# A block's mixture of experts on one core: where the shared expert's last batch stands, one buffer for each scattered tile, and five ring slots for experts

### What is the reference?

```python
h = _layernorm(x) * (1 + ca) + sa
x = x + ga * _L0_attn_ref(h, ...)          # time mixing and channel mixing (RWKV)
h = _layernorm(x) * (1 + cb) + sb          # "h5" in the kernel, x is "x4"
x = x + gb * _L0_ffn_ref(h, ...)

def _L0_ffn_ref(x, Wsh_up, Wsh_down, Wrt_up, Wrt_down, W_router):
    xt = x.reshape(2048, 512)
    sh_mid = gelu(einsum('th,ehd->ted', xt, Wsh_up))      # 2 shared experts, D = 256
    shared_out = einsum('ted,edh->th', sh_mid, Wsh_down)
    top_v, top_i = top_k(softmax(xt @ W_router), 2)       # 16 routed experts
    gate = sum(one_hot(top_i) * top_v[..., None], axis=1)
    rt_mid = gelu(einsum('th,ehd->ted', xt, Wrt_up))
    return shared_out + einsum('ted,edh->th', rt_mid * gate[:, :, None], Wrt_down)
```

### Which lines change?

The shared expert's first three batches (`SB` = 3) stay ahead of the loop; the fourth follows it. On TensorE `shared_up(3)` and `shared_down(3)` come behind the last slot, on ScalarE `gelu(3)` ahead of the scaling of the gathered tiles, on VectorE four `mid_lo` ahead of the combining of tile 0. For the last four tiles the shared result is added out of its bank in the combining, and `x4_s` is read in place of `base_s`. `h5l` has 16 tiles, laid over memory that is free once the channel mixing ends; its loads come earlier in SP's program, and the scatters wait for no buffer. The experts' ring has five slots apart from the shared expert's two, `bsb` lies over two of them and is loaded when the experts 11 and 12 are done, and the first split waits for all scatters.

```diff
+ERING = RING - BASE
+        h5l = sbuf(overlay, "h5l", [P, NT, H])
+        bsb = sbuf(overlay, "bsb", [P, NT, H])
-        h5l = sbuf(ph3, "h5l", [P, NH5, H])
         def ring_slot(e):
-            return (BASE + e) % RING
+            return BASE + e % ERING
         def load_h5l(t):
+                if t == 0:
+                    sp.wait_ge(s_kk, NB * MF)
+                    sp.wait_ge(s_kv, NB * MF)
+                sp.wait_ge(s_h5st[t % 2], 16 * (t // 2 + 1))
                 if t >= NH5:
-                    sp.wait_ge(s_scat[t % NH5], 32 * (t // NH5))
-                sp.dma_start(h5l[:, t % NH5], h5_s[t]).then_inc(s_h5l[t % NH5], 16)
+                    sp.wait_ge(s_h5l[t % NH5], 16 * (t // NH5))
+                sp.dma_start(h5l[:, t], h5_s[t]).then_inc(s_h5l[t % NH5], 16)
             store_h5T(last)
+            for t in range(4):
+                load_h5l(t)
             store_h5(last + 1)
...
             store_h5T(last + 2)
+            for t in range(4, 10):
+                load_h5l(t)
             store_h5(last + 3)
             store_h5T(last + 3)
+            load_h5r(8)
+            load_h5r(9)
             store_base(0)
             load_x4(2)
-            load_h5r(8)
-            load_h5r(9)
+            for t in range(10, 13):
+                load_h5l(t)
...
-            sp.wait_ge(s_rt, NT)
-            for t in range(3):
-                load_h5l(t)
             store_base(1)
             load_x4(3)
-            for t in range(3, NH5):
+            for t in range(13, NT):
                 load_h5l(t)
# PE
-            for b in range(1, NB):
+            for b in range(1, SB):
                 shared_down(b, [0, 1], first)
                 shared_down(b, [0, 1], rest)
                 shared_down(b, [2, 3], every)
-                if b + 1 < NB:
+                if b + 1 < SB:
                     shared_up(b + 1)
...
             down(r, 0, pairs * 2 + 1, pairs * 2 + 1)
+            for b in range(SB, NB):
+                shared_up(b)
+                shared_down(b, [0, 1], range(KT - 1))
+                shared_down(b, [0, 1], rest)
+                shared_down(b, [2, 3], every)
# DVE
-            for n in range(12, 16):
-                mid_lo(n)
-            for t in range(3 * TT, NT):
-                gb_shared(t)
-                base_add(t)
...
+                if t >= SB * TT:
+                    dve.wait_ge(s_dn, t + 1)
+                    ins = dve.tensor_tensor(g1b[:, t % NG], dn_of(t)[:, :], g1b[:, t % NG], ALU.add)
+                    ins.then_inc(s_gsh, 1)
...
+            mid_lo(12)
+            mid_lo(13)
+            mid_lo(14)
+            mid_lo(15)
+            combine(range(NT))
# ACT
+            gelu(3)
+            scaled(range(NT))
# POOL
                 if n % 2 == 0:
-                    if e + BASE < RING:
-                        pool.wait_ge(s_kk, NB * MF)
-                        pool.wait_ge(s_kv, NB * MF)
-                    elif e < RING:
-                        pool.wait_ge(s_dn, NT)
-                    else:
-                        end = pool.value_load(tend[0:1, e - RING:e - RING + 1], min_val=1, max_val=NS)
-                        pool.wait_ge(s_d4, end)
+                    if n == 0:
+                        for i in range(NH5):
+                            pool.wait_ge(s_scat[i], 32 * h5l_uses(i))
+                    if e >= ERING:
+                        expert_done(e - ERING)
...
+            for i in range(2):
+                expert_done(NE - ERING + i)
+                pool.tensor_tensor(thr[:, i:i + 1], zero[:, 0:1], zero[:, 1:2], ALU.add)
+                for t in range(i * NT // 2, (i + 1) * NT // 2):
+                    pool.dma_start(bsb[:, t], (base_s if t < SB * TT else x4_s)[t]).then_inc(s_bsl, 16)
```

More of the change, by code:

```diff
@@ L41 @@
 NH5 = 6
+SB = 3
+ERING = RING - BASE
 NG = 5
@@ L177, in adaln_block @@
         ph3 = ExitStack()
+        overlay = ExitStack()
+        sbuf(overlay, "ex_w_head5", [P, RING - 2, 2, UNIT], F32R)
+        h5l = sbuf(overlay, "h5l", [P, NT, H])
+        overlay.close()
+        overlay = ExitStack()
+        sbuf(overlay, "ex_w_head3", [P, BASE + 1, 2, UNIT], F32R)
+        bsb = sbuf(overlay, "bsb", [P, NT, H])
+        overlay.close()
         ex_w = sbuf(ph3, "ex_w", [P, RING, 2, UNIT], F32R)
@@ L199, in adaln_block @@
         x4l = sbuf(ph3, "x4l", [P, 2, H])
-        h5l = sbuf(ph3, "h5l", [P, NH5, H])
-        sbuf(ph3, "later_align", [P, 32])
+        sbuf(ph3, "later_align", [P, 6, H])
+        sbuf(ph3, "later_align2", [P, 32])
         later = sbuf(ph3, "later", [P, NE, NT])
@@ L212, in adaln_block @@
         sbuf(ph4, "ex_w4", [P, RING, 2, UNIT], F32R)
-        bsb = sbuf(ph4, "bsb", [P, NT, H])
-        gb2 = sbuf(ph4, "gb2", [P, NB, H])
+        sbuf(ph4, "ht4", [P, 2, KT, T], F32R)
+        sbuf(ph4, "h5r4", [P, 2, T])
         xsT = sbuf(ph4, "xsT", [P, 2, 2, KT, P], F32R)
         mbT = sbuf(ph4, "mbT", [P, 2, 2, 2, P], F32R)
+        mb = sbuf(ph4, "mb", [P, 2, H // 2])
+        sbuf(ph4, "mid0_rest", [P, H])
         ysb = sbuf(ph4, "ysb", [P, 2, H])
-        mb = sbuf(ph4, "mb", [P, 2, H // 2])
-        sbuf(ph4, "g1b_align", [P, H])
+        sbuf(ph4, "mid1_rest", [P, 6, H])
+        xsb = sbuf(ph4, "xsb", [P, 2, H])
+        gb2 = sbuf(ph4, "gb2", [P, NB, H])
         g1b = sbuf(ph4, "g1b", [P, NG, H])
-        xsb = sbuf(ph4, "xsb", [P, 2, H])
         g2b = sbuf(ph4, "g2b", [P, NG, H])
@@ L229, in adaln_block @@
         ps4.close()
+        ps5 = ExitStack()
+        for i in range(2):
+            psum(ps5, f"up5_ps{i}", [P, 512])
+        dn5_ps = [psum(ps5, f"dn5_ps{i}", [P, 512]) for i in range(6)]
+        ps5.close()
         s_const = sem("s_const")
@@ L410, in ring_slot, with mid_of, dn_of @@
         def ring_slot(e):
-            return (BASE + e) % RING
+            return BASE + e % ERING
+        def mid_of(b):
+            return mid[:, (b if b < SB else b - SB) % 2]
+        def dn_of(t):
+            return dn_ps[t % 3] if t < SB * TT else dn5_ps[(t - SB * TT) % 6]
         def ex_free():
@@ L790, in _ @@
                 sp.wait_ge(s_x4st[i], 16 * NT // 2)
-            sp.wait_ge(s_rt, NT)
-            for t in range(3):
-                load_h5l(t)
             store_base(1)
             load_x4(3)
-            for t in range(3, NH5):
+            for t in range(13, NT):
                 load_h5l(t)
-            for t in range(2, NT):
+            for t in range(2, SB * TT):
+                if t == 4:
+                    load_h5r(10)
+                    load_h5r(11)
                 store_base(t)
-                if t + 2 < NT:
+                if t + 2 < SB * TT:
                     load_x4(t + 2)
-                if t % TT == TT - 2 and t + 2 < NT:
+                if t % TT == TT - 2 and t // TT + 1 < SB:
                     load_gb(t // TT + 1)
[L804 to L807, removed]
+                if t == 7:
+                    load_h5r(12)
+                    load_h5r(13)
+                if SB == 3 and t == 8:
+                    load_h5r(14)
+                    load_h5r(15)
             for i in range(NH5):
@@ L828, in _ @@
             for i in range(2):
-                sp.wait_ge(s_basest[i], 16 * NT // 2)
+                sp.wait_ge(s_basest[i], 16 * SB * TT // 2)
             load_xs(2, 0, 1)
@@ L842, in _ @@
             sp.sem_inc(s_end, 1)
+            if SB == 2:
+                load_h5r(14)
+                load_h5r(15)
             for t in range(NT):
@@ L1045, in shared_up @@
                         pe.wait_ge(s_silo, NB * MF)
+                    if m == 0 and b == SB:
+                        pe.wait_ge(s_txhi, pairs * 2 + 2)
+                        pe.wait_ge(s_txlo, pairs * 2 + 2)
                     if n == 0:
@@ L1063, in shared_down @@
                     if 0 in parts:
-                        if t >= 3:
+                        if t == SB * TT:
+                            pe.wait_ge(s_g4, pairs * 2 + 1)
+                            pe.wait_ge(s_tmhi, pairs * 2 + 1)
+                            pe.wait_ge(s_tmlo, pairs * 2 + 1)
+                            pe.wait_ge(s_y4, pairs * 2 + 1 + AHEAD)
+                        if t >= SB * TT:
+                            if t >= SB * TT + 6:
+                                pe.wait_ge(s_gsh, t - 5)
+                        elif t >= 3:
                             pe.wait_ge(s_gsh, t - 2)
@@ L1071, in shared_down @@
                             pe.wait_ge(s_midlo, b * KT + k + 1)
-                        a = [mid[:, b % 2, i, k, j * P:(j + 1) * P] for i in range(2)]
+                        a = [mid_of(b)[:, i, k, j * P:(j + 1) * P] for i in range(2)]
                         w = [ex_w[:, 1, i, k * H:(k + 1) * H] for i in range(2)]
-                        mm = mm3(pe, dn_ps[t % 3][:, :], a, w, k == 0, k == KT - 1)
+                        mm = mm3(pe, dn_of(t)[:, :], a, w, k == 0, k == KT - 1)
                     if KT - 1 in parts:
@@ L1112, in _ @@
```

(70 more changed lines are left out.)

### What does the profiler show before the change?

One profiled execution on the slowest core, in us unless ns is written; L12 is line 12 of the kernel. 1 busy time (PEld: TensorE's weight loads), 2 busy tenths in 40 slices (PEclk: granted clock), 3 DMA queues, 4 the chain that ended last, 5 costly groups with the idle time before them and its releaser, 6 DMA issues.

```text
span 1046.5 us, 13508 instructions
## 1 busy us (share of the span) xinstructions
PE 906.1 (87%) x4254; PEld 725.9 (69%) x4255; DVE 520.4 (50%) x875; ACT 383.1 (37%) x630; POOL 399.1 (38%) x307
## 2 busy tenths in 40 slices
PE   7896899999989996999999999999687699999700
PEld 2564688787768885888888788887466677878600
DVE  5896998986561113511531261157445244444366
ACT  2664574747454422222221322452211233333222
POOL 3331100000215460150005014745547999882074
PEclk9899899999989998999999999999989799999955
DMA  8514422230644383267139825448786678774387
GB/s 343 162 41 162 142 97 97 90 121 1 193 153 137 109 261 114 91 214 204 56 126 281 257 81 171 129 155 271 242 311 227 215 258 263 254 253 155 120 240 242
DMA packets 118081, 184.01 MB, mean 176 GB/s; under 512 B 10360, under 2 KB 55416, under 8 KB 117264
## 3 DMA queue, kind: packets, MB, share of 16 engines
q1 hardware_dynamic: 107568, 147.73, 42.8%
q0 software_dynamic: 10464, 35.66, 10.7%
HBM read 107.54 MB, written 75.81 MB: 175 GB/s over the span
## 4 chain that ended last, share of the span: by engine, by line
PE 61%; DVE 13%; DMA 8%; SPq 5%; issue 5%; POOL 4%; ACT 3%; POOLq 0%; DVEq 0%; ACTq 0%
PE kk_ps L378 4%; PE kk_ps L379 4%; PE kk_ps L380 4%; PE kv_ps L380 4%; PE kv_ps L379 4%; PE kv_ps L378 4%; SPq L519 4%; PE up_ps L378 4%; PE mm_ps L378 4%; PE mm_ps L379 3%; PE mm_ps L380 3%; PE dn_ps L378 3%; PE up_ps L379 3%; PE up_ps L380 3%; PE dn_ps L380 2%
## 5 line engine op out<-in xcount | busy, mean ns | idle before, releaser
L1480 DVE TENSOR_TENSOR silu<-kk_ps,silu 128x512 fp32r<-128x512 f32 x64 | 44.3, 692 | 246.4 <-ACT silu L2016 246.4
L378 PE MATMUL kk_ps<-xk,cm_w 128*128 128x512 f32 x256 | 102.9, 402 | 11.2 <-DVE xk L1521 11.1
L2012 ACT ACTIVATE kk_ps<-kk_ps 128x512 f32<-128x512 f32 x64 | 37.2, 582 | 189.6 <-PE kk_ps L380 189.5
L379 PE MATMUL kk_ps<-xk,cm_w 128*128 128x512 f32 x256 | 100.9, 394 | 0.0
L380 PE MATMUL kk_ps<-xk,cm_w 128*128 128x512 f32 x256 | 100.7, 393 | 0.0
L380 PE MATMUL kv_ps<-cm_w,silu 128*128 128x512 f32 x256 | 99.7, 389 | 0.0
L378 PE MATMUL kv_ps<-cm_w,silu 128*128 128x512 f32 x256 | 99.6, 389 | 0.0
L379 PE MATMUL kv_ps<-cm_w,silu 128*128 128x512 f32 x256 | 99.6, 389 | 0.0
L2199 POOL TENSOR_TENSOR rs<-mv,neghalf 128x1 f32<-128x1 f32 x16 | 15.5, 970 | 169.1 <-DVE mv L1502 169.1
L2157 POOL TENSOR_TENSOR cm_w<-stage,cm_w 128x1024 fp32r<-128x1024 f32 x16 | 38.6, 2422 | 92.8 <-ACT cm_w L1827 92.8
L2164 POOL TENSOR_TENSOR rs<-mv,neghalf 128x4 f32<-128x4 f32 x12 | 13.6, 1135 | 157.2 <-DVE mv L1209 157.1
(11 more groups left out here) (224 smaller groups left out, 2346.7 us busy)
## 6 DMA issues: line engine op xcount, KB each, us to landing
xs_s<-zero SPq DMA_DIRECT2D x52, 256.0 KB, 3.7
stage<-in_wex POOLq DMA_DIRECT2D x26, 512.0 KB, 5.2
xsb<-xs_s SPq DMA_DIRECT2D x44, 256.0 KB, 3.3
ys_s<-ysb SPq DMA_DIRECT2D x41, 256.0 KB, 3.1
stage<-in_wcm SPq DMA_DIRECT2D x16, 512.0 KB, 3.9
wmod<-in_wmod SPq DMA_DIRECT2D x6, 1024.0 KB, 11.6
stage<-in_wtm SPq DMA_DIRECT2D x10, 512.0 KB, 6.5
ys_s<-zero SPq DMA_DIRECT2D x20, 256.0 KB, 3.7
```

The costliest lines, as they stand in the source:

```text
L378: pe.matmul(out, lhs[0], rhs[0], start=first, stop=False)
L379: pe.matmul(out, lhs[0], rhs[1], start=False, stop=False)
L1480: dve.tensor_tensor(silu[:, g % NSILU, 1, :], kk_ps[g % 2][:, :], silu[:, g % NSILU, 0, :].bitcast(F32), ALU.subtract).then_inc(s_silo, 1)
L2012: act.activation(kk_ps[g % 2][:, :], kk_ps[g % 2][:, :], ACT.Silu).then_inc(s_silu, 1)
```

### How fast was the old version?

| what | value |
|---|---|
| profiled execution, its own time | 1048.25 us |
| its span | 1046.5 us |
| mean granted TensorE clock | 0.946 of full speed |
| busy: PE, DVE, ACT, POOL | 87%, 50%, 37%, 38% |
| 740 to 760 us: PE busy, share of the DMA engines | 9.80 of 20 us, 0.96 |
| 760 to 780 us: the same | 19.10 of 20 us, 0.88 |
| 780 to 800 us: the same | 15.92 of 20 us, 0.75 |
| 850 to 900 us: PE busy, POOL busy | 46.78 and 45.48 of 50 us |
| 900 to 950 us: PE busy, POOL busy | 47.19 and 43.43 of 50 us |
| 950 to 970 us: POOL busy | 0 |
| from 990 us to the end: PE busy | 0 |

### Faster or slower?

The edit saved 2.5% of the run time.

The changed kernel takes 1023.04 us (median of 4 runs, 1021.38 to 1024.09) against 1049.23 us before (1045.65 to 1051.36): a ratio of 0.9752, 95% interval 0.9722 to 0.9783, so 26 us less. The forecast was 1039.5 us with a range of 1028 to 1052.

A forecast was written before the change was run, and what follows sets the result against it. The loop was taken as bound by TensorE, its start held by the fourth batch. 1049 - 25 (earlier loop) + 14.5 (tail) = 1038.5, plus 1 us for a wait on a split: 1039.5 us, range 1028 to 1052.

The forecast's parts named there:

- The loop starts at 790 us, 25 us earlier: Ahead of the slot loop: scatters land at about 783, first slots read by 788, loop starts at 790, 25 us earlier.
- The scatters' last issue: Ahead of the loop: without buffer waits the scatters end at about 777 us and land at about 783.
- the addition for tile 11: Last shared work ahead of the loop: ended at about 789 us before, expected somewhat sooner with h5l loaded earlier.
- The loop keeps its length: Slot loop, bound by TensorE: same length, with 1 us added for some wait on a split.
- The batch in the tail: Behind the loop: combining the first tile later adds 13.5 us through the ring, the added shared result 1 us: 14.5 us.
- four up units (20.5 us): Tail on TensorE: fourth mid part comes four up units, 20.5 us, plus about 2.5 us behind the last slot.
- this batch was 41 us of TensorE ahead of the loop: Ahead of the loop before the change: the fourth batch's 96 matmuls at 0.43 us take 41 us of TensorE.
- tile 0's store: Tail, first tile: 3 us of work and a 4.27 us store before its buffer is free.
- the sixth gather: Tail: first tile's buffer is free about 30 us behind the last slot; the sixth tile's gather came after 16.5 us before.
- The way to slower: Earlier h5l loads hold up SP's queue, loop waits for experts: only 8 of 25 us remain, 1055 us; slower given 0.13.
- the 71.4 us of the forecast: Stretch behind the last slot: 56.9 us before plus the 14.5 us predicted for the batch.

### Why the gain was larger than forecast

The main cause of the measured gain of 26 us: the loop over the slots begins 25.5 us earlier (first transposes at 789.4 instead of 814.9 us), while the fourth batch of the shared expert, put behind the loop, costs only 1.9 us there. Two reasons for the late start stood one behind the other. The loop waited for the last tile of the batch (its addition on VectorE ended at 811.0); had that been gone, it would have waited for the scatters, the last of them issued at 796.3, which had idled 19.6 us for the loads of the tiles into six buffers. With the batch moved and the ring of five, but the six buffers and late loads of before, the kernel took 1032.0 us (16.5 less than before); with sixteen buffers, early loads and the ring of five, but the batch ahead of the loop, 1047.0 us (1.5 less); with all of it 1023.0 us (26 less). The ring of five alone made no difference in the kernel before (1047.1 us, ratio 1.0003). The buffers with their early loads are worth 9 us, but only once the batch has gone; 4.9 us of that is the earlier start of the loop, the rest lies in and behind the loop and is not explained.

Point by point:

- *The loop starts at 790 us, 25 us earlier.* Right: 789.4. Two errors inside it cancelled. The scatters' last issue was put at about 777 and came at 783.1, since the positions were ready 4 us later and the 32 issues took more than their 40.6 us (two weight loads among them, and a few issues of 1.4 us); they landed at 786.3 instead of 783, but the loop began 3 us behind that, where 7 had been allowed; the addition for tile 11, put somewhat before 789, ended at 783.9.
- *The loop keeps its length, with 1 us added for a wait on a split of an expert's weights.* Nearly: 172.9 instead of 174.7 us. The 1.8 us lie mostly in its first slot: the first copy comes 12.3 us behind the first transposes, 13.6 before. No wait on a split came of the ring of five.
- *The batch in the tail, the stretch behind the loop, costs 14.5 us.* **This is the step that failed**, and the mechanism in it was right: ScalarE and VectorE take the fourth batch's parts first, tile 0's buffer comes free later, the ring of five gather buffers passes the delay on. What was mis-sized is the term "four up units (20.5 us)". It used 0.43 us for a matmul, from a row at 764 us of the kernel before. There TensorE had just idled for 6.2 us and ran at a granted clock of 0.50, the lower level of 1.2 GHz, from 761.0 to 765.7; from 766.2 on its matmuls began 0.23 us apart again, and the moved batch itself ran at that spacing from 790 to 806 us (71 matmuls in 16 us). So the forecast's reading that this batch was 41 us of TensorE ahead of the loop was wrong as well; it took about 23 us there, from 779.8 to 806.6 without 4.1 us of idling. Behind the last slot TensorE comes out of the busy loop; the granted clock is 1.00 (2.4 GHz), matmuls begin 0.23 us apart, and the four up units take 11 us. The fourth part is ready 12.7 us behind the last slot instead of 23, and tile 0's store takes 3.2 us instead of 4.3; the sixth gather is issued 18.4 us behind the slot instead of 30 (16.5 before), and the tail grows by 1.9 us.
- *The way to slower* (loads that hold up the queue, a loop that waits for experts). Its first half was real, but smaller: the positions, which the scatters need, came 4 us later than before. Its second half did not come about.

Two runs show that size. With the fourth batch left out, the tail is 56.7 us against 58.8 with it. With its up units run twice, so that they last the 22 us that had been assumed, the tail is 70.1 us, near the 71.4 us of the forecast, and the kernel takes 1036.4 us.

The windows of the changed kernel's tail show the clock (us, busy and instructions of PE, PEld, DVE, ACT, POOL, then PEclk, the granted clock, the DMA engines' share, GB/s):

```profile
962.33:982.33 20.00, 20.00 (x90) 16.57 (x89) 10.48 (x16) 7.40 (x13) 10.93 (x12) 1.00 0.57 171
982.33:1002.33 20.00, 1.65 (x8) 1.03 (x6) 14.11 (x21) 5.05 (x7) 15.58 (x15) 0.61 0.91 279
```

90 matmuls in 20 us: such a count was to be had before the change too. A duration read off a chain at a slow stretch was taken instead.

The Trainium skill (*TensorE: Matmul & The Clock Gate*, section *Back-to-back issue gap*) gives the gap of an isolated matmul of N columns as about N/1.2 ns at the low level and N/2.4 + 2.5 ns at the high one, 427 and 216 ns for 512 columns, and about 131 ns for 512 columns in a stream of weight loads and matmuls. The trace agrees with the first (0.43 us at a clock of 0.50) and comes near the second (0.23 us at 1.00), but not with the third: these are pairs of a weight load and a matmul, and they begin 0.23 us apart, which is the number to use here.

What the early loads cost is shown only in part. The positions were ready at 736.3, 733.5 and 731.5 us in the three profiled kernels with six buffers, and at 740.4 to 743.6 in the five with sixteen. In the changed kernel VectorE waits 2.9 us in the middle of the routing for the first `base_s` store, which takes 5.4 us to land among the loads; each of the five kernels with sixteen buffers has such a wait (2.3 to 4.5 us), and none of the three with six has. Then TensorE idles 3.1 us and runs the next six matmuls 0.43 us apart. When six of the loads were moved behind that store, the wait turned up at the second store (3.2 us), TensorE idled 3.7 us behind it and ran twelve matmuls 0.43 us apart, the positions came no earlier (740.5), and the kernel took 1026.5 us. An order that gives back the whole delay was not found, and how much there is to be had stays open.

### What carries over to other kernels?

Price moved TensorE work at the clock of the place where it will run, and by the distance between starts, or the count in a busy window: neither the length of one matmul (0.39 us here, at a spacing of 0.23) nor the spacing in a stretch that follows an idle time (0.43) is that price. Where a loop waits for two things that end one behind the other, each alone looks poor (16.5 and 1.5 us) and both together give more than their sum (26 us), so look for what stands next before judging one of them. A ring of buffers in the tail hides a delay of its first tile only as far as the issues of the gathers take that long anyway (16.5 us to the sixth gather here), and passes on the rest: the batch delayed that gather by 1.9 us and cost 1.9 us of tail, and 11 us more on TensorE became 11.3 us of tail.

### What did the runs show of the hardware?

- A short idle time of TensorE can cost more than itself. In the changed kernel it idles 3.14 us for a `mid` at 724.8 us, and the six that follow start about 0.43 us apart, the first pair 0.59, where they had been 0.23 apart; the granted clock is 0.50 from 727.9 to 730.5 us. In the kernel before, 2.85 us of idling ahead of 784.14 had no such effect: the clock was 1.00 from 784 to 789 us. The changed kernel:

```profile
724.39 0.39 PE L397 MATMUL up_ps<-ht,ex_w 128*128 128x512 f32 x1
727.92 0.80 PE L395 MATMUL up_ps<-ht,ex_w 128*128 128x512 f32 x1 [3.14 <-DVE mid L1607]
728.51 0.63 PE L396 MATMUL up_ps<-ht,ex_w 128*128 128x512 f32 x1
728.94 0.63 PE L397 MATMUL up_ps<-ht,ex_w 128*128 128x512 f32 x1
```

- Indirect transfers of one tile (128 rows of 2 KB) are mostly issued 1.27 us apart on GpSimd even with a loaded buffer for every tile: 0.96 us each, and 0.30 us between. 32 of them held the loop back from 740.9 to 784.1 us.
- Executions of one kernel spread by over 1%: the kernel before took 1043 to 1055 us in the 26 runs beside the experiments. In the one pair of profiled executions that shows it (the kernel before, and the ring of five alone, spans 1046.5 and 1037.3 us, with the same code up to the positions), the positions were ready 4.8 us apart and the loop began 7.9 us apart (814.9 and 807.0), so most of the 9.2 us lay ahead of the loop.
